# Attention scores as f32 products in four row groups, from packed keys and repeated queries

**Profiler page.** How to read it: one execution, slowest core, us unless ns; L and a number is a source line. 1 busy time by engine, 2 the same in 40 slices (tenths; PEclk the granted TensorE clock), 3 DMA queues, 4 the chain that set the end, 5 groups by cost and what they waited for, 6 DMA issues and landing times.

```text
span 1422.4 us, 18633 instructions
## 1 busy us (share of the span) xinstructions
PE 1205.8 (85%) x6253; PEld 483.6 (34%) x6253; DVE 1032.1 (73%) x1727; ACT 636.8 (45%) x772; POOL 540.6 (38%) x530
## 2 busy tenths in 40 slices
PE   3688883375999999945699999999898999999996
PEld 1466662042443434412233333333222222222221
DVE  5399998862756666567778889888766677777771
ACT  3666664334545455322134443444563344444443
POOL 8000000346677777774777777770000000000000
PEclk9899996697999999955599999999899999999999
DMA  1445540055433333115111111110011100000000
GB/s 41 112 113 126 111 102 1 0 171 193 148 120 111 113 117 107 47 48 121 51 51 52 50 52 50 51 51 2 1 41 38 26 0 0 0 0 0 0 0 15
DMA packets 59201, 86.58 MB, mean 61 GB/s; under 512 B 12358, under 2 KB 39494, under 8 KB 58246
## 3 DMA queue, kind: packets, MB, share of 16 engines
q1 hardware_dynamic: 44166, 55.09, 14.9%
q0 software_dynamic: 14976, 30.70, 7.4%
HBM read 72.12 MB, written 7.34 MB: 56 GB/s over the span
## 4 chain that ended last, share of the span: by engine, by line
PE 63%; DVE 21%; issue 8%; DMA 4%; ACT 2%; SPq 2%; DVEq 1%; ACTq 0%
PE psum L1677 15%; PE psum L1811 15%; PE psum L1793 8%; PE psum L1836 7%; PE psum L1840 6%; DVE maxes L1075 4%; PE psum L1649 3%; DVE products_or_attention L693 2%; PE psum L1518 2%; PE psum L1687 2%; DVE probs_and_weighted L693 2%; DVE probs_and_weighted L822 1%; DVE quads L341 1%; PE psum L1641 1%; DVE stats L588 1%
## 5 line engine op out<-in xcount | busy, mean ns | idle before, releaser
L493 POOL DMA_INDIRECT tile_data<-quad_table,index_u x468 | 492.0, 1051 | 179.3 <-issue 141.8
L1075 DVE TENSOR_REDUCE maxes<-psum 128x1 f32<-128x512 f32 x512 | 338.0, 683 | 124.8 <-PE psum L1793 119.8
L1443 ACT ACTIVATE probs_and_weighted<-psum 128x1024 f32<-128x1024 f32 x256 | 262.3, 1024 | 352.4 <-PE psum L1840 352.2
L1811 PE MATMUL psum<-probs_and_weighted,quads 128*64 128x512 f32 x1024 | 279.0, 623 | 0.1
L1677 PE MATMUL psum<-scratch,quad_rows_or_splits 128*128 128x512 f32 x486 | 226.8, 608 | 22.8 <-DVE scratch L908 22.8
L1840 PE MATMUL psum<-products_or_attention 67*128 (+1 forms) x512 | 155.2, 384 | 1.1 <-DVE products_or_attention L1099 1.1
L1677 PEld LDWEIGHTS psum<-scratch,quad_rows_or_splits 128*128 128x128 f32 x486 | 87.8, 192 | 135.5 <-issue 135.5
L919 DVE TENSOR_TENSOR probs_and_weighted<-psum,quads 128x512 f32<-128x512 f32 x81 | 55.6, 687 | 99.4 <-PE psum L1677 93.0
L341 POOL TENSOR_SCALAR quads<-x_state,norm 32x4096 f32<-32x4096 f32 x6 | 34.1, 5683 | 235.2 <-DVE norm L577 234.3
L1793 PE MATMUL psum<-products_or_attention 128*128 128x512 bf16 x256 | 104.0, 420 | 16.4 <-DVE maxes L1075 14.4
L1570 PE MATMUL psum<-quad_rows_or_splits 64*128 64x128 f32 x1152 | 83.3, 287 | 26.9 <-DVE products_or_attention L693 18.3
(11 more groups left out here) (204 smaller groups left out, 1362.6 us busy)
## 6 DMA issues: line engine op xcount, KB each, us to landing
products_or_attention<-positions SPq DMA_DIRECT2D x32, 576.0 KB, 8.2
products_or_attention<-bands SPq DMA_DIRECT2D x18, 768.0 KB, 10.5
tile_data<-quad_table,index_u POOLq DMA_INDIRECT x468, 2.5
quads<-bands SPq DMA_DIRECT2D x9, 768.0 KB, 9.4
products_or_attention<-quad_rows_or_splits SPq DMA_DIRECT2D x16, 256.0 KB, 5.0
quad_table<-quad_rows_or_splits SPq DMA_DIRECT2D x4, 768.0 KB, 5.1
tile_data<-quad_rows_or_splits SPq DMA_DIRECT2D x8, 256.0 KB, 4.6
quad_table<-quad_rows_or_splits SPq DMA_DIRECT2D x2, 640.0 KB, 7.0
```

Source lines behind the costliest of these rows:

```text
L493: pool.indirect_dma_start(out=out[:, k * CORNERS * C:(k + 1) * CORNERS * C], out_offset=None, in_=table, in_offset=bass.IndirectOffsetOnAx ...
L1075: v.reduce_max(maxes[:, c // NBLK, c % NBLK:c % NBLK + 1], psum[:, FREE + c % 2, :], AXIS_X)\
L1443: act.activation(probs[:, s % 2, :], psum[:, SCORES + 2 * (s % 2):SCORES + 2 * (s % 2) + 2, :] .rearrange("p a n -> p (a n)"), ACT.Exp).th ...
L1811: last = pe.matmul(psum[2 * C * h:2 * C * h + 2 * C, SUMS, :], f3[b][:, 2 * s + h, :], probs[:, s % 2, BLK * h:BLK * h + BLK], start=s == ...
```

**Old kernel.**

| What | Before |
|---|---|
| time, median of 3 runs | 1425.84 us (1424.85 to 1426.16) |
| the profiled execution's own time | 1425.58 us |
| its span in the profile | 1422.4 us |
| mean granted TensorE clock | 0.924 of 2.4 GHz |
| PE busy | 1205.8 us (85%) |
| DVE busy | 1032.1 us (73%) |
| ACT busy | 636.8 us (45%) |
| POOL busy | 540.6 us (38%) |
| chain that ended last | PE 63%, DVE 21%, issue 8%, DMA 4% |

**Task.**

```python
x = x + _L0_conv_ref(_gn(x), ...)     # deformable 3x3, batch norm, relu
x = x + _L1_conv_ref(_gn(x), ...)     # 1x1 with signs
x = x + _L2_conv_ref(_gn(x), ...)     # deformable 3x3
x = x + _L3_conv_ref(_gn(x), ...)
def _L3_conv_ref(x, w1, b1, w2, b2, w3, b3):
    xf = x.reshape(Bb, Cc, N)
    f1 = jnp.einsum('oc,bcn->bon', w1, xf) + b1[None, :, None]
    f2 = jnp.einsum('oc,bcn->bon', w2, xf) + b2[None, :, None]
    f3 = jnp.einsum('oc,bcn->bon', w3, xf) + b3[None, :, None]
    A = jax.nn.softmax(jnp.einsum('bcn,bcm->bnm', f1, f2), axis=-1)
    out = jnp.einsum('bcm,bnm->bcn', f3, A) + xf
```

**Change tried.** The three-way splits and their transfers between partitions go. A product with the projection weights repeated four times (w_rep) leaves the queries in f32 on all four groups of 32 partitions (q_rep); the keys are packed so that group i holds key tile 4s + i. Four f32 products with 32 rows each, one to a row group, give the scores of four key tiles, and four bf16 products with three rows each add the negated maxima. There is one set of four score banks; the exponential runs on two halves of it. The approximate scores of the maxima now fill both FREE banks, and one reduction of 1024 takes them. The values come from products with the state and need no transposes. A block's queries are copied to q_now one block ahead. The band images are turned and copied between the offset products of the second image, the bands are dumped before the second image's rows are stored, and several memsets move into the dense stage.

```diff
-CHUNKS = [2] * 8 + [3] * 4 + [2] * 2 + [0] * 2
-MERGED_CHUNKS = [2, 2, 3, 3, 1, 2, 3, 3, 1, 2, 3, 3, 2, 2, 0, 0]
-LAST_CHUNKS = [0] * 7 + [4] * 8 + [0]
+MAXIMA = 16
+SCORED = [2, 2, 2, 3, 3, 2, 2, 0]
+MERGED_SCORED = [1, 3, 1, 3, 2, 3, 3, 0]
+LAST_SCORED = [0, 0, 0, 4, 4, 4, 4, 0]
...
+            store_rows(0)
             sp.wait_ge(bands_made, 1)
...
-            sp.wait_ge(indexed, B)
-            sp.wait_ge(rows_turned, 9 * B)
+            sp.wait_ge(indexed, 1)
+            sp.wait_ge(rows_turned, 9)
             sp.wait_ge(bands_turned, BAND_PAIRS)
             for m in range(STEPS // 3):
+                if m == 1:
+                    store_rows(1)
+                    sp.wait_ge(indexed, B)
+                    sp.wait_ge(rows_turned, 9 * B)
...
# VectorE
-            def split(b, j):
...
+            def read_fill(b, n, block=None):
...
+                if kind in "qk":
+                    v.wait_ge(high_taken, lin(taken(b, fills), 1, 1))
...
+                    v.scalar_tensor_tensor(dst, dst, keep_rest[:, c:c + 1], bank, ALU.mult, ALU.add).then_inc(fill_read, 1)
...
+            def largest(b, j, pairs_of):
+
+                for c in pairs_of:
+                    v.wait_ge(chunk_scored, lin(queries(b, j), MAXIMA, c + 1))
+                    v.reduce_max(maxes[:, c // 4, c % 4:c % 4 + 1], psum[:, FREE:FREE + 2, :].rearrange("p a n -> p (a n)"),
+                                 AXIS_X).then_inc(maxed, 1)
...
+            def take_queries(b, j):
...
+                wait(v, scored, lin(queries(b, j), 2 * KEY_QUADS))
...
+                v.tensor_copy(q_now, q_rep[b][:, here]).then_inc(q_ready, 1)
...
+                for s in range(KEY_QUADS):
                     if prepare is not None:
                         prepare(s)
+                    if tiles and s % 2 == 0 and s:
+                        finish(1, *merged_pair(j, s // 2 - 1))
+                    if tiles and s % 2 == 0:
+                        weight_corners(1, *merged_pair(j, s // 2))
+                    largest(b_next, nxt, range(c, c + scored_at[s]))
+                    c += scored_at[s]
+                    if tiles and s % 2 == 0:
+                        sum_corners(1, *merged_pair(j, s // 2))
+                    if s == KEY_QUADS - 1 and more:
+                        take_queries(b_next, nxt)
                         negated(b_next, nxt)
+                    if s and not first:
+                        sum_part(b, prev, s - 1)
...
# ScalarE
+                    for h in range(2):
+                        act.wait_ge(scored, lin(n, 2, h + 1))
+                        act.activation(probs[:, s % 2, 2 * BLK * h:2 * BLK * (h + 1)],
+                                       psum[:, SCORES + 2 * h:SCORES + 2 * h + 2, :].rearrange("p a n -> p (a n)"),
+                                       ACT.Exp).then_inc(probs_ready, 1)
...
# TensorE
+            def score_pairs(b, j, pairs_of):
...
+                for c in pairs_of:
+                    wait(pe, maxed, lin(n, 1, c))
...
+                    for h in range(2):
+                        lo = BLK * (2 * (c % 4) + h)
+                        last = pe.matmul(psum[:, FREE + h, :], qa[b][:, tile_of_q], ka[b][:, lo:lo + BLK],
+                                         start=True, stop=True)
+                    last.then_inc(chunk_scored, 1)
...
+                for s in range(KEY_QUADS):
+                    n = (var, KEY_QUADS * stp, KEY_QUADS * (start + NBLK * b) + s)
+                    wait(pe, probs_ready, lin(n, 2))
+                    if s == 0:
+                        pe.wait_ge(q_ready, lin((var, stp, start + NBLK * b), 1, 1))
+                    for i in range(4):
+                        mine = slice(C * i, C * i + C)
+                        pe.matmul(psum[:, SCORES + i, :], keys[b][mine, P * s:P * s + P], q_now[mine, :],
+                                  start=True, stop=False)
                     if s == 0:
                         pe.wait_ge(nm_rows, lin((var, stp, start + NBLK * b), 1, 1))
+                    for i in range(4):
+                        mine = slice(C * i, C * i + SPLITS)
+                        done = pe.matmul(psum[:, SCORES + i, :], ones_h[mine, :], nm_row[mine, :], start=False, stop=True)
+                        if i % 2:
+                            done.then_inc(scored, 1)
...
+                    score_pairs(b_next, nxt, range(c, c + min(m, 1)))
+                    if s == 1:
+                        wait(pe, sums_copied, lin((var, stp, start + NBLK * b)))
+                    for half in range(2):
+                        if weighing:
+                            weigh(*earlier, half)
+                        score_pairs(b_next, nxt, range(c + min(m, 1 + half), c + (min(m, 2) if half == 0 else m)))
                     c += m
+                    if tiles and s % 2 == 0:
+                        turn(1, *merged_pair(j, s // 2))
+                    if tiles and s % 2 == 1:
+                        convolve(1, *merged_pair(j, s // 2))
```

More of the change, by code:

```diff
@@ L115, in build @@
         work = sb("probs_and_weighted", [P, 4 * BLK + CORNERS * TAPS * C])
-        probs = work[:, 0:4 * BLK].rearrange("p (u n) -> p u n", u=2)
+        keys = [work[:, KEY_QUADS * P * b:KEY_QUADS * P * (b + 1)] for b in range(B)]
         weighted = work[:, 4 * BLK:4 * BLK + CORNERS * TAPS * C]
@@ L300, in tile_no, with fill_kind, fill_bank @@
             return (var, 2 * step, 2 * start + FIRST_OF[b] + u)
[L304 to L312, removed]
+        def fill_kind(n):
+            if n < NBLK:
+                return "k", n
+            if n == NBLK or n > NBLK + 4:
+                return "q", max(0, n - NBLK - 4)
+            return ("p", n - NBLK - 1) if n < NBLK + 3 else ("v", n - NBLK - 3)
+        def fill_bank(b, n):
+            return SAMPLES if b else SCORES + n % 4
+        FILL_AT = [(NBLK - 2, d) for d in range(2, KEY_QUADS)] + [(NBLK - 1, d) for d in range(KEY_QUADS)]
         PARTS_BANK, ADDED_BANK, TURNED_BANK = 3, 4, 4
@@ L341, in quad_write, with taken, fill_ahead, scored_in @@
             return op(dst, src, scale, bias, ALU.mult, ALU.add)
+        def taken(b, fills):
+            var, stp, start = fills
+            if not isinstance(var, int):
+                return (var, stp, start - 4 * (b + 1))
+            n = start - FILLS * b
+            passed = 0 if n <= NBLK else 4
+            return (0, 0, start - passed - 4 * b)
+        def fill_ahead(j):
+            var, stp, start = j
+            return (var, stp, start + FIRST_FILLS + FILLS)
+        def scored_in(b, last, tiles):
+            if last:
+                return LAST_SCORED if b == 0 else NONE_SCORED
+            return MERGED_SCORED if tiles else SCORED
         @block.sync
@@ L1011, in l3_normed @@
                 v.tensor_scalar(one_more[rows, :], norm[rows, n, 0:1], 1.0, None, ALU.add)
-                v.tensor_scalar(g3[0][0:C, :], x_of[0], norm[rows, n, 0:1], norm[rows, n, 1:2], ALU.mult, ALU.add)\
+                v.tensor_scalar(g2[0:C, :], x_of[0], norm[rows, n, 0:1], norm[rows, n, 1:2], ALU.mult, ALU.add)\
                     .then_inc(g3_ready, 1)
-            def split(b, j):
[L1017 to L1027, removed]
-                else:
-                    step(last)
@@ L1031, in take_values @@
[L1031 to L1042, removed]
+            def read_fill(b, n, block=None):
+                kind, at = ("q", None) if block is not None else fill_kind(n)
+                if block is None:
+                    block = (0, 0, at)
+                lo = lin(block, BLK)
+                here = slice(lo, lo + BLK) if isinstance(lo, int) else bass.ds(lo, BLK)
+                fills = n if isinstance(n, tuple) else (0, 0, n + FILLS * b)
+                bank = psum[:, SAMPLES if isinstance(n, tuple) else fill_bank(b, n), :]
+                if kind in "qk":
+                    v.wait_ge(high_taken, lin(taken(b, fills), 1, 1))
+                    if n == 0 and b == 0:
+                        v.wait_ge(rest_cols, 1)
+                    dst = (qa if kind == "q" else ka)[b][:, here]
+                    c = 0 if kind == "q" else 1
+                    v.scalar_tensor_tensor(dst, dst, keep_rest[:, c:c + 1], bank, ALU.mult, ALU.add).then_inc(fill_read, 1)
+                    return
+                v.wait_ge(filled, lin(fills, 1, 1))
+                if kind == "p":
+                    v.tensor_copy(keys[b][:, BLK * at:BLK * at + BLK], bank).then_inc(fill_read, 1)
+                else:
+                    v.tensor_copy(f3[b][:, 16 * at:16 * at + 16, 0:C], bank.rearrange("p (t c) -> p t c", t=16))\
+                        .then_inc(fill_read, 1)
@@ L1121, in sum_part, with attend @@
                     v.tensor_tensor(x_of[b][:, here], x_of[b][:, here], quotient, ALU.add).then_inc(x_final, 1)
-            def attend(b, j, first=False, last=False, tiles=False, prepare=None):
+            def take_queries(b, j):
+                if isinstance(j[0], int) and j[2] == 0:
```

(172 more changed lines are left out.)

319 lines of the change are left out of this document (120 added, 199 removed).

**Effect.** The edit cost 8.1% of the run time.

The kernel with the change takes 1541.7 us (median of 8 runs, 1540.46 to 1542.79), the kernel before 1425.35 us beside it (8 runs, 1423.93 to 1427.18): a ratio of 1.0815, with a 95% interval of 1.0803 to 1.0827. The profiled execution took 1542.72 us, with a span of 1540.9 us.

| Stage | before, us | after, us | difference |
|---|---|---|---|
| up to the normalised state of image 0 | 628.4 | 611.4 | -17.0 |
| from there to the first query block | 79.9 | 119.9 | +40.0 |
| six query blocks beside gathered tiles | 278.9 | 363.3 | +84.3 |
| last two query blocks of image 0 | 112.7 | 113.2 | +0.5 |
| image 1, to the end | 322.4 | 333.1 | +10.7 |

The account below looks back on a forecast made before the run. The prediction took TensorE and VectorE to share the limit where the change acts. Tile blocks +54 us, early bands -14, work gone ahead of attention -18 and between images -17 summed to +5 us: about 1431 us, range 1380 to 1475 us.

Parts of the forecast that it names:

- The f32 scores of four key tiles run side by side in four row groups; a quad of scores is 1.15 us.: Scores of four key tiles: products about 0.9 us, 1.15 us with maxima rows, where two pairs took 1.7 us.
- the forecast's 0.22 us a product: Score products: 0.22 us each, read from 32 products of the same shape class running from 254.7 to 261.8 us.
- The pairs of maxima go round in 1.97 us, and the second image is even.: Second image: each pair waits for the last maximum, 1.97 us a cycle; a block stays about 39 us, as before.
- The cycle: Maxima through one bank pair: 0.43 us products, 0.35 us handoffs, 1.2 us for a 1024-wide maximum, 1.97 us together.
- A quad with two pairs: Four key tiles with two maxima pairs: 1.15 + 1.97 + 0.43 + 1.01 = 4.56 us, against 4.82 us before.
- Beside tiles a block loses about 9 us, 54 us in all.: Six tile blocks: stall plus corner sums queued behind maxima, 12.9 to 14.9 us per tile against 11.40 us; +54 us.
- Splits, memsets and transfers gone ahead of attention: -18 us.: Ahead of attention: splits, memsets and spreading transfers, the last landing at 662.6 us, no longer stand there; -18 us.
- Band images early: -14 us.: Before the dense stage: bands loaded before the second image's rows are stored, the load having ended at 332.6 us; -14 us.
- The same saving between the two images: -17 us.: Between the images: splits, memsets and spreading transfers gone there as well; -17 us.

**Why the prediction failed.**

The forecast was 1431 us, about the same as before with a range of 1380 to 1475 us; the change measured 1541.7 us against 1425.35 us. The main cause is the new coupling of TensorE to VectorE inside a quad, the step of four key tiles, where waits for two results stood in TensorE's order: the pair of maxima products waits for the maximum of the pair before, and the turn of a gathered tile for corner sums that VectorE does behind the maxima of the same quad. With 32 maxima of 512 in two banks in turn the kernel took 1465.9 us; with the turn one quad later 1472.0 us; with both 1408.0 us, 1.2% faster than before the change. These two edits gave back 133.7 us, more than the 116 us that the change had lost, and left the f32 scores, the packed keys and the early band images as they were. Put alone into the kernel before, maxima of 1024 in one pair of banks cost 27.6 us (1452.95 us), and nothing beside gathered tiles: there it cost only in the new order of the quad.

The forecast's sum was +5 us, and the spans differ by 118.5 us. Of the 113.5 us between the two, 58 us are the stage ahead of attention (counted as -18 us, measured +40.0 us), 30.3 us the six query blocks beside gathered tiles (+54, +84.3), 17.5 us the work between the images (-17, +0.5) and 10.7 us the second image (0, +10.7); the part up to the normalised state came out 3 us better (-14, -17.0). Step by step:

- *The f32 scores of four key tiles run side by side in four row groups; a quad of scores is 1.15 us.* Right in mechanism: with the products for the negated maxima it measured 1.29 us from the scores to the next product, against 1.7 us for two pairs of key tiles before. The four f32 score products alone took 0.96 us (1260.34 to 1261.30), where one f32 product of 33 rows took 1.05 us in the same block. The Trainium skill, TensorEngine Tiling (Array Packing), Key Properties, says that different tiles can load weights and multiply in parallel; the trace agrees, since eight weight loads and eight f32 records of 32 x 128 stand within 1.14 us. That the size came so near is in part luck: the forecast's 0.22 us a product was read from products with 32 output columns, in a stretch with a mean granted clock of 0.67.
- *The pairs of maxima go round in 1.97 us, and the second image is even.* The cycle was right (1.93 us), the sum 2.3 us a block too low: 41.26 us against 38.93 us, +10.7 us in the second image. A quad with two pairs was 4.76 us long, counted as 4.56 us: its scores took 0.14 us more than counted and its second pair 0.53 us in place of 0.43 us. The sum also left out a block's f32 query product for a later block (1.05 us) and a wait of 1.15 us for a maximum that VectorE took behind other work of its own. With the maxima in two banks the block was 38.0 us.
- *Beside tiles a block loses about 9 us, 54 us in all.* The direction was right and the term too small: 14.1 us a block, 84.3 us in all. The forecast took the turn's wait as part of the maxima's stall; it is a cause of its own, worth 69.7 us when the turn was moved alone. And the forecast has no term for TensorE's clock. The granted clock in these blocks fell from 0.99 before to 0.88 after, with stretches at 1.2 GHz. On the chain of the changed kernel the same turn (L1691) and the same scores (L1896) are seen at either level, the second time behind a quad in which TensorE had waited for two maxima and a sum (0.81, 0.31 and 2.48 us):

```profile
764.58 0.53 PE psum L1691 x3
765.11 1.07 PE psum L1896 x8
...
780.21 0.88 PE psum L1691 x3
781.08 2.02 PE psum L1896 x8
```

  The same number of TensorE records took 281.7 us of busy time in these blocks as changed and 245.2 us with both edits, at a clock of 0.98; so I put about 36.5 us of the 84.3 us down to products at the lower clock, which no run tested by itself. The Trainium skill, TensorE: Matmul & The Clock Gate, Part 1, says that the clock depends on how busy TensorE has recently been; beside tiles the runs agree, since the clock came back from 0.88 to 0.98 when the waits were taken out. Ahead of attention busy time alone did not bring it: there TensorE multiplied for 33.1 us without a pause and the granted clock stayed at 0.50.
- *Splits, memsets and transfers gone ahead of attention: -18 us.* This step failed outright, and by most: the stage from the normalised state to the first query block grew by 40.0 us. The forecast counted what goes and put what comes in its place at nothing. Before, eight products with 96 output columns gave queries, keys and values in 14.0 us, and transposes of the values took 3.8 us. Now nine f32 products of queries and keys (15.7 us), eight of packed keys (3.6 us) and 32 of values (13.8 us) ran on TensorE one behind the other for 33 us, and seven more query products later for 12.9 us, all at a clock of 0.50. With both edits in place, leaving most of the value products and of six later query products out shortened the stage by 18.3 us. By the trace, a tile pair's work is exposed as well: before, it was done from 652.3 to 661.8 us, while the last transfers were on their way (landing at 662.6 us); after, it stands alone behind the projections, from 647.7 to 657.2 us. A further 11.9 us were the maxima in one pair of banks, which came back with two banks. The remaining 10 us or so were not taken apart by a run; on the chain of the kernel with fewer projections, 12.8 us of later query products, cut short, and of their reading by ScalarE and VectorE are left between the groups of maxima.
- *Band images early: -14 us.* Right in mechanism and a little too large: the first dense product came at 326.3 us against 336.5 us, some 10 us earlier. That the normalised state came 17.0 us earlier is also due to memsets of 7.9 us gone from in front of it, which the forecast had counted in its -18 us.
- *The same saving between the two images: -17 us.* It did not come: the last two query blocks of the first image, which prepare the second, took 113.2 us, 0.5 us more than before. There too maxima go in single pairs, four to a quad; with the maxima in two banks the two blocks took 107.1 us and with both edits 104.8 us, 7.9 us less than before the change. What kept the other 9 us away was not taken apart.

The forecast's chances were nearly even, 0.45 for faster and 0.49 for slower. Its range ended at 1475 us because the stage ahead of attention stood in the sum as a gain and because nothing stood there for the clock: beside tiles, TensorE's waits were paid for a second time where its clock fell.

**What to carry to other kernels.**

When work is regrouped into larger steps, list for each product in TensorE's order which VectorE result it waits for, and count what stands between the two: two buffers of 512 cost more VectorE time than one of 1024 (2 x 0.68 us against 1.22 us) and were still worth 75.8 us here. Place a consumer one step behind its producer, not at the end of the producer's own step. Price each product that replaces a transfer at the clock granted in that stage, and look at what the transfer's wait had been covering.

**What the runs showed of the hardware.**

- Four f32 products of 32 rows, 128 columns and 512 moving columns, one to a row group, and four bf16 products of three rows behind them, took 1.29 us at 2.4 GHz (granted clock 1.00) from the first start to the next product.
- A maximum over 1024 f32 in PSUM took 1.22 us, over 512 0.68 us.
- Four such f32 products took 0.96 us to the start of the bf16 products behind them; one f32 product of 33 rows, 128 columns and 512 moving columns took 1.05 us at the same clock.
- In the stage ahead of attention f32 products of 33 rows ran on TensorE for 33.1 us without a pause, and the granted clock stayed at 0.50 (1.2 GHz). In the six query blocks beside gathered tiles it changed between 1.2 and 2.4 GHz, 0.88 in the mean, with 81.6 us of waits for VectorE; with both edits, and 25.4 us of such waits, the mean was 0.98.
